# Reordering a gated delta-rule layer: gate, recurrence and mixing moved among the engines

### What is the reference?

```python
q, k, v = silu(short_conv(x @ W.T))            # 4 taps
delta = delta_rule(l2norm(q), l2norm(k), v, beta)   # chunks of 32, a 32x32 solve, a state carried on
paths = (fir3(v), fir63(v), delta, v)
gate_in = concat(x, mean and variance of each path and head)
probs = floor_and_renormalise(softmax(gelu(gate_in @ w1.T + b1) @ w2.T + bias))
out = rmsnorm(sum(probs[i] * paths[i])) @ Wo.T
x = layernorm(x + out)
```

### What does the change do?

1. **Gate and query-key products.** On TensorE `at_products` leave `stage1b`. The gate of pair i follows directly. `turn_norms` of the queries stands behind its first chunk, `rank` behind its second. The products run after the gate, one group of the four before the logits and three behind them, in the order 1, 0, 3, 2. ScalarE's copies are now `keep_at`, behind its gate.
2. **x buffer.** `xg` becomes two buffers with a semaphore each. The second shares its memory with `r_sb` and `u_sb` of the recurrence, so its load waits for the recurrence's end (r_out, r_sx). It stands on SP's queue ahead of `solve_dmas`, where it stood behind `load_xa`.
3. **Order on VectorE.** In the recurrence `state` and `output` come ahead of other work in each chunk, and `bn` calls move. Four of them (`late_rows`) go to the next pair's key stage, behind taps 5, and `stats` goes between the two halves of the masking. In the last step `late_rows` stays at the end of the recurrence.
4. **Mixing.** `mix_pool` and its buffer `tmp` go. VectorE does these three operations for each half, the two products in `weigh`, the sum in `add_two`. `load_v` waits for them alone.

The diff, cut to its core (lines that only drop a `[:]` from `r_sb` and `u_sb` are left out, and the lines are moved to the left):

```diff
@@ -464,10 +464,10 @@
 s_bd = sb("s_bd", [P, 4, P])
-r_sb = sb("r_sb", [P, 2, HEADS, DH]); u_sb = sb("u_sb", [P, 2, HEADS, DH])
+ru = sb("ru", [P, 2, 2, HEADS, DH]); r_sb, u_sb = ru[:, 0], ru[:, 1]
 v_tok = sb("v_tok", [P, PT, D]); delta = sb("delta", [P, PT, D])
-xg = sb("xg", [P, CH, SEQ])
+xg_own = sb("xg", [P, CH, SEQ])
 sh = sb("sh", [P, 2, TPB, D]); lo = sb("lo", [P, 2, TPB, D]); x1, slot_u = keep["x1"], keep["slot_u"]
@@ -482,7 +482,7 @@
 z1 = z
-tmp = kraw[:, 0, :].rearrange("p (t c) -> p t c", c=D)
+xg = (xg_own[:], ru[:].rearrange("p k b h d -> p k (b h d)"))
 raw_logits = conv
@@ -492,7 +492,7 @@
 w_in = sem("weights_in"); pool_c = sem("pool_const"); dve_c = sem("dve_const"); act_c = sem("act_const")
-xa_in, xg_in = sem("xa_in"), sem("xg_in")
+xa_in, xg_in = sem("xa_in"), [sem(f"xg_in{i}") for i in range(2)]
 v_in = sem("v_in")
@@ -512,7 +512,7 @@
 sm_dve, sm_exp = sem("softmax_dve"), sem("softmax_exp")
-mixp, mix = sem("mix_pool"), [sem(f"mix_dve{i}") for i in range(2)]
+mixd, mix = sem("mix_rest"), [sem(f"mix_dve{i}") for i in range(2)]
 sq_ok, rms_rt = sem("rms_squared"), sem("rms_rooted")
@@ -575,12 +575,15 @@
         def load_xg(i, b):
-            hold(sp, gate_mm, 4 * (2 * i + b))
-            sp.dma_start(xg[:], xd[:, :, bass.ds(i * PTOK + b * SEQ, SEQ)]).then_inc(xg_in, 16)
+            if b:
+                hold(sp, r_out, 4 * (i + 1))
+                hold(sp, r_sx, 3 * (i + 1))
+            else:
+                hold(sp, gate_mm, 8 * i)
+            sp.dma_start(xg[b], xd[:, :, bass.ds(i * PTOK + b * SEQ, SEQ)]).then_inc(xg_in[b], 16)
         def load_v(i):
-            hold(sp, mixp, 6 * i)
-            hold(sp, st_dve, ST * i)
+            hold(sp, mixd, 6 * i)
             sp.dma_start(v_tok[:], tok("v_d")[:, bass.ds(i * PT, PT), :]).then_inc(v_in, 16)
@@ -623,11 +626,11 @@
                 store_x1(i - 1)
+            load_xg(i, 1)
             if has_next:
...
                 load_xa(i + 2)
-            load_xg(i, 1)
             if has_next:
@@ -695,18 +698,6 @@
-        def mix_pool(i, b):
-            half = 2 * i + b
-            p3 = lambda k: lg[:, 16 * b:16 * b + 16, k:k + 1].to_broadcast([P, 16, DH])
-            v3 = lambda x: x.rearrange("p t (h d) -> p (t h) d", d=DH)
-            pool.wait_ge(sm_dve, 11 * (i + 1))
-            pool.wait_ge(st_dve, ST * (i + 1))
-            need(pool, mixp, 3 * half)
-            pool.tensor_tensor(v3(tmp[:]), v3(v_tok[:, b * TPB:(b + 1) * TPB]), p3(3), ALU.mult).then_inc(mixp, 1)
-            pool.tensor_tensor(v3(sh[:, b]), v3(sh[:, b]), p3(0), ALU.mult).then_inc(mixp, 1)
-            pool.wait_ge(mixp, 3 * half + 2)
-            pool.tensor_tensor(sh[:, b], sh[:, b], tmp[:], ALU.add).then_inc(mixp, 1)
-
         def scatter(i):
@@ -724,10 +715,8 @@
                 scatter(i - 1)
-            mix_pool(i, 0)
             if has_next:
                 mask_at(i + 1)
-            mix_pool(i, 1)
         step(0, False, True)
@@ -851,16 +840,19 @@
                 select(p, g)
-            for jj in range(4):
-                if jj < 2:
-                    pe.wait_ge(a_kept, 8 * p + 6 + 2 * jj)
-                else:
-                    pe.wait_ge(at_kept, 8 * p + 2 * (jj - 1))
-                at_products(p, jj)
-                if jj == 1:
-                    turn_norms(p, 1)
-            if last is not None:
-                rank(last)
+
+        AT_ORDER = (1, 0, 3, 2)
+
+        def at_first(p):
+            pe.wait_ge(a_kept, 8 * (p + 1))
+            at_products(p, AT_ORDER[0])
+
+        def at_rest(p):
+            need(pe, raw_kept, 2 * p)
+            at_products(p, AT_ORDER[1])
+            for k in (2, 3):
+                pe.wait_ge(at_kept, 8 * p + 2 * (k - 1))
+                at_products(p, AT_ORDER[k])
@@ -978,30 +970,36 @@
-        def gate(i, b, has_next):
+        def gate(i, b, has_prev, has_next):
             half = 2 * i + b
+            if has_prev and not b:
+                pe.wait_ge(rt, RT * (i - 1) + 1)
             pe.wait_ge(st_dve, ST * (i + 1))
...
             w.then_inc(st_turned, 1)
-            pe.wait_ge(xg_in, 16 * (half + 1))
+            pe.wait_ge(xg_in[b], 16 * (i + 1))
             for c in range(HID_CH):
...
                 for k in range(CH):
-                    mm(X[c % 2][:], w1x[:, k, c * P:(c + 1) * P], xg[:, k, :], start=k == 0, stop=False)
+                    mm(X[c % 2][:], w1x[:, k, c * P:(c + 1) * P], xg[b][:, k, :], start=k == 0, stop=False)
                 if c == 0:
...
                 mm(X[c % 2][:], w1s[:, c * P:(c + 1) * P], st_t[:], start=False, stop=True).then_inc(gate_mm, 1)
+                if has_next and b == 0 and c == 0:
+                    turn_norms(i + 1, 1)
+                if has_prev and has_next and b == 0 and c == 1:
+                    rank(i - 1)
...
             elif has_next:
-                pe.wait_ge(at_kept, 8 * (i + 2))
+                pe.wait_ge(a_kept, 8 * (i + 2))
             else:
@@ -1091,6 +1089,9 @@
         stage1b(0)
+        turn_norms(0, 1)
+        at_first(0)
+        at_rest(0)
@@ -1108,9 +1109,13 @@
             for b in range(2):
-                gate(i, b, has_next)
+                gate(i, b, has_prev, has_next)
+            if has_next:
+                at_first(i + 1)
             for b in range(2):
                 turn_logits(i, b, has_prev, has_next)
+            if has_next:
+                at_rest(i + 1)
         step(0, False, True)
@@ -1153,7 +1158,6 @@
                 need(act, k_turned, 4 * p)
-                need(act, mixp, 6 * (p - 1))
             if g == 4:
@@ -1196,11 +1200,13 @@
             root_squares(p, 1)
+
+        def keep_at(p):
             for n_ in range(PT):
-                jj, par = n_ // 2, n_ % 2
+                jj, par = (1, 0, 3, 2)[n_ // 2], n_ % 2
                 act.wait_ge(at_mm, 8 * p + n_ + 1)
                 A(at_t[:, 2 * jj:2 * jj + 2, par::2, :],
-                  (B2, B3, B4, B5)[n_ % 4][:].rearrange("p (t m s) -> p t m s", t=2, m=2),
+                  (B2, B3, B4, B5)[2 * (jj % 2) + par][:].rearrange("p (t m s) -> p t m s", t=2, m=2),
                   ACT.Copy).then_inc(at_kept, 1)
@@ -1327,6 +1333,7 @@
         stage1b(0)
+        keep_at(0)
         group_a(1, 0)
@@ -1339,6 +1346,8 @@
                 gate(i, b)
+            if has_next:
+                keep_at(i + 1)
             merge_and_mix(i, has_next, has_after)
@@ -1414,6 +1423,8 @@
             taps_of(p, 5)
+            if not first:
+                late_rows(p - 1)
             dve.wait_ge(beta_ok, 2 * (p + 1))
@@ -1425,12 +1436,12 @@
                                 ALU.mult).then_inc(a_kept, 1)
+                if n_ == 3 and not first:
+                    stats(p - 1)
             taps_of(p, 6)
...
                 choose(last)
-            if not first:
-                stats(p - 1)
             norm(p, 1)
@@ -1530,43 +1541,52 @@
                 row_stats(i - 1, 0)
-            dve.wait_ge(r_out, 4 * i + 1)
-            bn(0, 3)
+                dve.wait_ge(r_out, 4 * i + 1)
+            else:
+                dve.wait_ge(r_out, 4 * i + 1)
+                bn(0, 3)
             residual(1)
+            if has_prev:
+                bn(0, 3)
             if has_next:
                 taps_of(i + 1, 2)
+            state(1)
+            output(1)
             if has_prev:
...
                 row_stats(i - 1, 1)
-            state(1)
+
+            residual(2)
             for b in range(2):
...
             bn(0, 0)
-            output(1)
-
-            residual(2)
+            bn(0, 1)
+            bn(1, 0)
             if has_next:
...
                 scale_norm(i - 1)
-            bn(0, 1)
+            state(2)
+            output(2)
+
+            residual(3)
             dve.wait_ge(r_out, 4 * i + 2)
             bn(1, 3)
-            state(2)
-            bn(1, 0)
-            output(2)
-
-            residual(3)
+            bn(1, 1)
             if has_next:
                 taps_of(i + 1, 4)
-            bn(1, 1)
             dve.wait_ge(r_out, 4 * i + 3)
             bn(2, 3)
-            for q in (2, 3):
-                bn(q, 0)
-                bn(q, 1)
+            bn(2, 0)
             output(3)
+            if not has_next:
+                late_rows(i)
+
+        def late_rows(i):
+            bn(2, 1)
+            bn(3, 0)
+            bn(3, 1)
             dve.wait_ge(r_out, 4 * i + 4)
@@ -1598,7 +1618,6 @@
             dve.wait_ge(logit_mm, 2 * (i + 1))
-            need(dve, mixp, 6 * i)
             V.tensor_tensor(t16(lg), SM[:, 128:256].rearrange("p (t k) -> p t k", t=PT),
@@ -1633,15 +1652,21 @@
             V.tensor_tensor(v3(dlt), v3(dlt), p3(2), ALU.mult).then_inc(mix[b], 1)
+            val = v_tok[:, b * TPB:(b + 1) * TPB]
+            V.tensor_tensor(v3(val), v3(val), p3(3), ALU.mult).then_inc(mixd, 1)
+            V.tensor_tensor(v3(sh[:, b]), v3(sh[:, b]), p3(0), ALU.mult).then_inc(mixd, 1)
...
```

(13 more changed lines are left out.)

8 lines of the change are left out of this document (4 added, 4 removed).

### What does the profiler show before the change?

One profiled execution on the slowest core, in us unless ns is written; L12 is line 12 of the kernel. 1 busy time (PEld: TensorE's weight loads), 2 busy tenths in 40 slices (PEclk: granted clock), 3 DMA queues, 4 the chain that ended last, 5 costly groups with the idle time before them and its releaser, 6 DMA issues. The chain is left out here.

```text
span 2141.0 us, 40454 instructions
## 1 busy us (share of the span) xinstructions
PE 1542.6 (72%) x12217; PEld 1172.9 (55%) x12218; DVE 1399.9 (65%) x3875; ACT 864.5 (40%) x1606; POOL 601.3 (28%) x497
## 2 busy tenths in 40 slices
PE   6783439778778878788797788694329999999600
PEld 3462228557567466476385576482317777777400
DVE  7992364786886877877877877874554444444476
ACT  6761423424434433434334335232314444444333
POOL 6781110030240330330520600705153333333200
PEclk9996767868969959869869779787559999999855
DMA  5658440132332332431531431335122222222486
GB/s 194 202 188 208 111 89 2 41 89 70 78 93 70 90 94 56 118 85 38 130 90 30 120 89 40 91 109 185 37 84 80 89 85 87 87 85 89 152 308 225
DMA packets 304913, 225.26 MB, mean 105 GB/s; under 512 B 181792, under 2 KB 272928, under 8 KB 304512
## 3 DMA queue, kind: packets, MB, share of 16 engines
q1 hardware_dynamic: 282816, 166.15, 28.6%
q0 software_dynamic: 15616, 44.62, 5.8%
q10 hardware_dynamic: 6336, 12.58, 1.8%
HBM read 131.47 MB, written 91.82 MB: 104 GB/s over the span
## 5 line engine op out<-in xcount | busy, mean ns | idle before, releaser
L682 POOL TENSOR_SCALAR_AFFINE_SELECT B_z<-B_z 128x1024 f32<-128x1024 f32 x8 | 10.1, 1266 | 754.4 <-DMA B_z<-scr_a 754.4
L1945 POOL DMA_INDIRECT y_d<-C_yb,C_dest x136 | 130.4, 959 | 304.1 <-ACT C_yb L2055 292.8
L1385 DVE SCALAR_TENSOR_TENSOR B_conv<-B_ps_x,B_cw,B_conv 128x511 f32<-128x511 f32 (+2 forms) x192 | 143.5, 747 | 84.9 <-ACT B_conv L1147 79.8
L422 POOL DMA_INDIRECT xs_d<-x,slot_u x128 | 133.6, 1043 | 112.6 <-DVE m_acc L1766 75.9
L2182 DVE TENSOR_TENSOR C_xt_low<-C_ps_x,C_xt_high 128x256 fp32r<-128x256 f32 x136 | 57.7, 424 | 145.1 <-ACT C_xt_high L2039 144.0
L995 PE MATMUL B_ps_x<-B_xg,B_w1x 128*128 128x512 f32 x256 | 132.6, 643 | 15.7 <-DMA B_xg<-xT 15.6
L1147 ACT ACTIVATE B_conv<-B_ps_x,B_cw 128x512 f32<-128x512 f32 x64 | 44.0, 687 | 220.2 <-PE B_ps_x L756 219.9
L2176 DVE TENSOR_TENSOR C_av<-C_sg,C_ps_g 128x256 f32<-128x256 f32 x136 | 57.3, 421 | 113.7 <-ACT C_sg L2049 113.7
L756 PE MATMUL B_ps_x<-B_xa,B_wk 128*128 128x512 f32 x128 | 77.0, 734 | 66.3 <-DVE B_sel L1377 44.9
L1979 PE MATMUL C_ps_g<-C_w_high,C_xt_high 128*128 x272 | 122.3, 450 | 0.3 <-issue 0.3
L1979 PE MATMUL C_ps_g<-C_w_high,C_xt_low 128*128 x272 | 108.8, 400 | 0.0
(11 more groups left out here) (323 smaller groups left out, 4400.0 us busy)
## 6 DMA issues: line engine op xcount, KB each, us to landing
C_xb<-xs_d SPq DMA_DIRECT2D x136, 132.0 KB, 2.1
area<-y_d ACTq DMA_DIRECT2D x12, 1024.0 KB, 5.7
A_band<-fir_long POOLq DMA_DIRECT2D x32, 256.0 KB, 6.1
A_work<-xT SPq DMA_DIRECT2D x16, 512.0 KB, 5.0
v_d<-A_v_tok SPq DMA_DIRECT2D x16, 512.0 KB, 3.3
short_d<-A_sh_tok SPq DMA_DIRECT2D x16, 512.0 KB, 3.2
B_xa<-xT SPq DMA_DIRECT2D x8, 1024.0 KB, 6.4
B_v_tok<-v_d SPq DMA_DIRECT2D x8, 1024.0 KB, 6.1
```

What stands on the lines that cost most here:

```text
L422: pool.indirect_dma_start(t["xs_d"][:, :], bass.IndirectOffsetOnAxis(ap=slot_u[:, c:c + 1], axis=0), x1[:, b, j, :], None).then_inc(done, 16)
L1385: V.scalar_tensor_tensor(conv[:, g % 2, k:], X[g % 2][:, :SEQ - k], cw[:, g // 4, gg % CH, 3 - k:4 - k], conv[:, g % 2, k:], ALU.mult, ALU ...
L1945: pool.indirect_dma_start(t["y_d"][:, :], bass.IndirectOffsetOnAxis(ap=dest[:, q:q + 1], axis=0), yb[:, u], None).then_inc(y_out[u], 16)
```

### How long did it take before?

| what | us |
|---|---|
| median of 3 runs (lowest, highest) | 2145.23 (2145.06, 2148.52) |
| the profiled execution | 2142.69 |
| its span, first to last instruction | 2141.0 |
| TensorE busy (share of the span) | 1542.6 (72%) |
| VectorE busy | 1399.9 (65%) |
| ScalarE busy | 864.5 (40%) |
| GpSimd busy | 601.3 (28%) |
| mean granted clock of TensorE | 0.817 of 2.4 GHz |

### Did it help?

Change in run time: -1.5%.

The changed kernel takes 2112.2 us (median of nine runs, 2104.1 to 2126.5) where the kernel before takes 2145.4 on the same chip: a ratio of 0.985, with a 95% interval of 0.982 to 0.987. The profiled execution took 2111.1 us, 31.6 less than that of before; its span is 2109.4. The forecast was 2119, in a range of 2104 to 2139. GpSimd's busy time fell from 601.3 us to 463.4, TensorE's from 1542.6 to 1528.7, VectorE's from 1399.9 to 1384.7; these sums say little, so the reading goes by one turn of the chain.

A forecast was written before the change was run, and what follows sets the result against it. No engine is full; one chain through solver, DMA, merges with recurrence, and key stage bounds each step. Seven turns of 3.65 us (25.6) plus 0.5 make 26 us off 2142.7, 2116.7; plus 2.5 for the median, 2119, range 2104 to 2139.

The forecast's parts named there:

- seven turns: Seven repeats of the chain through the engines, each 3.1 + 0.55 = 3.65 us shorter, 25.6 us in all.
- Recurrence order: `state(1)` goes ahead of `add_out` and `row_stats` on VectorE; the first `keep_k` was to come 6.0 us sooner.
- Key stage: First `keep_k` to the final masked products: 17.2 us instead of 14.9, with four `bn` calls and `stats` added.
- A: The key stage's final masked products on VectorE, forecast to be done 3.6 us sooner, at 1014.9.
- A to solver: From the final masked products through rank and `place`, ending at 1030.4 after the mask's 1028.8; solver starts 3.1 us sooner.
- DMA link: Solved blocks go out and back by DMA between solver's copy and merges, 13.9 us; no gain counted.
- Merges: First merge to the 64-wide products, VectorE mixing alone: 12.9 us instead of 13.5, 0.55 us sooner.
- Last step: Gate starts 5.2 us later, the 1.64 us x wait goes, mixing gains 4.1: net 0.5 us sooner.
- the mask did not decide: Rival: TensorE keeps full clock in the gate's first chunks, so `place` ends near the mask's 1028.8; 2105 us, chance 0.20.
- the gate did not hold back the rank: Rival: both gate chunks run wholly at 1.2 GHz, rank at 1031.0, 0.2 us a turn there; 2139 us, chance 0.12.
- the recurrence did not get longer: Rival: solves of s=2 and s=3 come 3 us late in every step; slower, 2157 us, chance 0.07.
- The fourth rival: The recurrence loses its gain in part: `keep_k` only 3 to 5 us sooner, 2125 to 2140 us, chance 0.11.

The follow-up runs named there:

- rank_early: The changed kernel with TensorE's transposes of the norms and the rank product behind gate chunk 0 instead of chunk 1: 2100.0 us, ratio 0.980.
- res_only: The changed kernel with only the third residual put ahead of `add_out(1)` and its statistics on VectorE: 2102.5 us, ratio 0.981.
- bn_only: The changed kernel with only the three early sums (rows 0 and 1) moved behind the fourth residual on VectorE: 2113.1 us, ratio 0.985.

### Why was the prediction right, and where it was not?

The forecast of 2119 us held to 7 us and the chain through rank and `place` is the one that decided, but its terms are off in both directions and partly make up for each other: seven turns were to give 25.6 us and gave 32.0. In each turn the recurrence gave 1.1 us less than forecast, and the merges and the DMA link together 1.4 more; that the sum came so near is in part luck.

- **Recurrence order**: `keep_k` was to be 6.0 us sooner. It is 4.9 on average, for a reason that was not in the working: 3.7 in the step shown, where the clock falls after TensorE's wait for the third residual (70.8 in place of 74.5), 7.6 where it stays (66.9). I had the third solve right, 2.7 us sooner: counted from the 64-wide products it is 2.6 sooner in this step (51.9 and 49.3 us behind them) and 3.1 in the mean of the six middle turns. The wait ahead of it, 1.79 us, is hardly shorter than the 2.03 that the new order was to take away, and I left open what a pause there would do to the clock, which I asked about for the gate alone. The kernel before could have told me. Behind its 2.03 us wait the products with the queries took 2.07 us and not 1.16. TensorE's timeline, and the window around it with its granted clock of 0.63:

```profile
976.72 2.07 PE L932 MATMUL B_ps_b<-B_s_bd,B_q_t 128*128 128x128 f32 x8 [0.69 <-DVE B_delta L1519]
...
976.00:979.00 3.00, 2.31 (x10) 2.20 (x10) 1.95 (x3) 0.00 (x0) 0.00 (x0) 0.63 0.00 0
```

There the full clock was back when the third solve began, at 981.10 (1.90 us); in the change the fall comes behind that solve and lasts some 10 us. The solve of s=3, forecast 3.4 sooner, is 0.5 sooner on average with the fallen clock and 4.7 with the full one.
- **Key stage**: 17.2 us were forecast for `keep_k` to A, from 14.9; it is 16.7, from 14.8. The sums and the statistics went into it as said.
- **A to solver**: 15.5 forecast, 15.5 to 15.6 in four of the steps, 15.0 in the first two turns and 14.4 in the one where the gate's clock recovered sooner. The rank held the solver, as rank_early shows; the mask was 2.1 us behind, for the 1.6 forecast.
- **DMA link**: said to be unchanged. It is 0.7 us shorter a turn, and the step missed here is that I gave the x buffer no worth in seven turns. I had looked for a wait on the chain and found it under the solver; what it does to the transfers behind it I did not ask.
- **Merges**: 12.9 forecast, 12.8 measured. The gain is 1.3 a turn and not 0.55, since the 13.5 us of before that I read in the earlier trace rows were the shortest of the six turns with a mix in them (the others take 13.8 to 14.8). The term should have been taken from their mean.
- **Last step**: 0.5 us sooner forecast, 0.5 later measured. From the solver's start to the softmax it takes 6.7 longer (3.6 were forecast): TensorE waits 3.44 us for the third residual, and the solve behind that wait takes 3.68 us, at the low clock. The mix gives 4.4 for the 4.1 forecast, from 19.2 to 14.8 us, and what follows the first sum of squares is 1.8 shorter, which was not forecast.
- **The rivals**: the mask did not decide in the change, the gate did not hold back the rank for longer than was reckoned, and the recurrence did not get longer. The fourth rival, that `keep_k` comes only 3 to 5 us sooner, did occur (4.9); its price of 2125 to 2140 did not, because of the merges and the DMA link. The page "TensorE: Matmul & The Clock Gate" of the Trainium skill (the section on psum-queue depth-cycling), which says that short idle times between groups of matmuls can make the clock swing, had been weighed for the gate. The trace agrees with it in another place, the recurrence, behind a single wait of 1.79 us.

### What carries over to other kernels?

In a chain over several engines, work moved ahead of an instruction that TensorE waits for costs twice: the wait (about 1 us of a step here), and the products behind it at half the clock if the clock falls (some 3 to 4 us). So order the slower engine's fillers behind whatever the next product needs, and look for the next such place after each repair, since repairing one moved the pause to another (2102.5 and 2113.1 us) until all were gone (2078.8). Before a term of a repeated link goes into the sum, read all its repetitions; and ask of a wait that is hidden what else it makes late.

### What did the runs show of the hardware?

The same pause does not always have the same end. In the changed kernel TensorE waits 1.79 us ahead of the third solve in two steps that follow each other; after one of them the clock is at half for some 10 us (0.63 over 14), in the other it stays at full. Up to there the two differ by 1.1 us, by how soon the full clock is back after the merges (the second solve starts 38.4 and 37.3 us behind the 64-wide products); but 37.3 also stands ahead of a fall in the second turn of the same profile, so I can't say what decides. That such falls are the scatter of the change's runs, from 2104 to 2127 us, fits their mean granted clocks of 0.815 to 0.804 and is not shown beyond that: res_only and bn_only, with falls in four of six turns of their profiles, scatter by only 3.0 and 3.5 us in five and four runs. The engine ran at the low clock while it was busy (13.54 of 14 us in the first window above), and came back to the full one by 976.

VectorE and GpSimd, each with operations that read two tiles of SBUF, ran at a common pitch of 2.9 us where VectorE alone needs 1.15. A share of the work given to GpSimd there is no help but a loss of 20 us over the layer. Small instructions are held as well: beside a select of 1.26 us a cast of 128x16 took 0.93 us in rank_early for its usual 0.17.
